# A retention layer and a mixture of experts in one kernel: row sums in other banks, silu ahead of the normalisation, a halved first normalisation, matmuls on zeros

## The diff under test

- `p_warm`: 24 matmuls of a 128x128 tile of zeros, at given places of the order.
- The row sums of sequences 0 and 1 go to the experts' banks, so that their scores wait for `state` and `silu` and not for `s2`. The row sums contract over 64 rows and not 128, into two banks, for every sequence.
- `a_weight` multiplies the outputs by silu(g) on VectorE before the normalisation's factor is there; `a_og` multiplies by that factor (GpSimd from sequence 2 on). It was factor times silu on GpSimd and then times the output on VectorE.
- The first sequence's normalisation (`osq`, `ms`, `tt`, `ln`, `rs`, `og`) works in two halves.
- `a_out` starts after two of four masks; the masks come in the order 2, 3, 0, 1.
- Sequence 0 attends only over itself, so its attention is its own value, copied by ScalarE; `b_prod` and `b_prodv` of sequence 1, `b_core` and `a_qkc` of sequences 0 and 1 go from GpSimd to VectorE. The softmax layout is head-major.
- `a_rstd` loads its table before its wait.
- `ORDER` is another list throughout.

```diff
+ROWSUMS_APART = 2
+HALVED = 1
+MASK_ORDER = (2, 3, 0, 1)
...
-        ps = [ctx.enter_context(nc.psum_tensor(f"bank{i}", [P, 512], F32)) for i in range(8)]
+        front = ctx.enter_context(nc.psum_tensor("bankf", [P, 2, 512], F32))
+        expert_banks = ctx.enter_context(nc.psum_tensor("bankm", [P, NM, 512], F32))
+        ps = [front[:, 0], front[:, 1]] + [ctx.enter_context(nc.psum_tensor(f"bank{i}", [P, 512], F32))
+                                           for i in range(2, 8 - NM)]
...
+        def rowsum_banks(i):
+            return expert_banks if i < ROWSUMS_APART else front
+
+        def norm_parts(i):
+
+            if i >= HALVED:
+                return [(slice(0, 2 * SLEN), k1[:])]
+            return [(slice(0, SLEN), k1[:, 0:SLEN]), (slice(SLEN, 2 * SLEN), m_banks[1][:, 0:SLEN])]
+
+        def norm_count(i, u=0):
+            return i + min(i, HALVED) + u + 1
...
@@ GpSimd
-            def a_weight(i):
-                eng.wait_ge(sem("rs"), i + 1)
-                eng.wait_ge(sem("silu"), i + 1)
-                eng.tensor_tensor(wgt[:], rs[:], silu[:, i % 2], ALU.mult).then_inc(sem("wgt"), 1)
+            def a_og(i):
+                if i < VECTOR_FIRST:
+                    return
+                eng.wait_ge(sem("rs"), norm_count(i))
+                eng.wait_ge(sem("wgt"), i + 1)
+                eng.tensor_tensor(og[:], wgt[:], rs[:], ALU.mult).then_inc(sem("og"), 1)
...
@@ ScalarE
             def a_rstd(i):
 
                 group = next(g for g in RSTD_GROUPS if g[0] == i)
+                exp_ln()
                 eng.wait_ge(sem("a_aggr"), NC * (group[-1] + 1))
                 if i == 0:
                     eng.wait_ge(sem("eps"), 2)
-                exp_ln()
...
             def b_kv(i):
                 eng.wait_ge(sem("qkv"), i + 1)
+                if i == 0:
+                    for c in range(NC):
+                        own = b_banks[i][:, c * QKV + D + KVD:(c + 1) * QKV]
+                        copy(aon[:, c].rearrange("p (r f) -> p r f", r=QPK),
+                             own.unsqueeze(1).to_broadcast([P, QPK, KVD]), "own_value")
...
@@ TensorE
+            def p_warm(i):
+
+                if i == 0:
+                    eng.wait_ge(sem("warm"), 1)
+                mm((b_banks[1] if NB > 1 else m_banks[2])[:, 0:P], warm[:], warm[:], start=True, stop=True)
...
             def a_rowsums(i):
                 eng.wait_ge(sem("qkc"), i + 1)
-                eng.wait_ge(sem("state"), i + 1)
+                if i >= ROWSUMS_APART:
+                    eng.wait_ge(sem("state"), i + 1)
+                    eng.wait_ge(sem("silu"), i + 1)
+                elif i >= 1:
+                    eng.wait_ge(sem("tt"), norm_count(i - 1, len(norm_parts(i - 1)) - 1))
                 for u in range(2):
-                    last = mm(f1[:, u * SLEN:(u + 1) * SLEN], same_head[:, u * P:(u + 1) * P], qkc[:],
+                    rows = slice(u * D // 2, (u + 1) * D // 2)
+                    last = mm(rowsum_banks(i)[:, u, 0:SLEN], same_head[rows, u * P:(u + 1) * P], qkc[rows, :],
                               start=True, stop=True)
                 last.then_inc(sem("rowsum"), 1)
 
             def a_scores(i):
                 eng.wait_ge(sem("qo"), i + 1)
-                eng.wait_ge(sem("silu"), i + 1)
-                eng.wait_ge(sem("s2"), i + 1)
+                if i < ROWSUMS_APART:
+                    eng.wait_ge(sem("state"), i + 1)
+                    eng.wait_ge(sem("silu"), i + 1)
+                else:
+                    eng.wait_ge(sem("s2"), i + 1)
...
             def a_out(i):
-                eng.wait_ge(sem("sm"), 4 * (i + 1))
+                eng.wait_ge(sem("sm"), 4 * i + 2)
+                eng.wait_ge(sem("state"), i + 1)
...
+            def a_out_rest(i):
+                eng.wait_ge(sem("sm"), 4 * (i + 1))
+                heads(i, range(4)).then_inc(sem("o"), 1)
...
@@ VectorE
+            def a_weight(i):
+                eng.wait_ge(sem("osq"), norm_count(i, len(norm_parts(i)) - 1))
+                eng.wait_ge(sem("silu"), i + 1)
+                tt_(wgt[:], k0[:], silu[:, i % 2], ALU.mult).then_inc(sem("wgt"), 1)
...
             def a_mask(i):
-                for r in range(4):
+                for r in MASK_ORDER:
...
             def a_og(i):
-                eng.wait_ge(sem("wgt"), i + 1)
-                tt_(og[:], k0[:], wgt[:], ALU.mult).then_inc(sem("og"), 1)
+                if i < VECTOR_FIRST:
+                    eng.wait_ge(sem("wgt"), i + 1)
+                    for u, (part, _) in enumerate(norm_parts(i)):
+                        eng.wait_ge(sem("rs"), norm_count(i, u))
+                        tt_(og[:, part], wgt[:, part], rs[:, part], ALU.mult).then_inc(sem("og"), 1)
```

More of the change, by code:

```diff
@@ L48 @@
[L48 to L57, removed]
@@ new lines @@
+a_stats:2 a_aggr:1 a_rowsums:0 a_mask:0 a_rstd:1 p_warm:13 a_s2:0 p_warm:14 p_warm:15 a_out:0 a_xh:1
+a_out_rest:0 a_stats:3 a_T:1 a_aggr:2 a_osq:0 p_warm:16 a_xh:2 a_ms:0 a_xT:1 a_weight:0 a_qk:1 a_tt:0 a_ln:0
+a_aggr:3 a_vmm:1 a_rotate:1 a_rs:0 p_warm:17 a_v:1 a_g:1 a_og:0 a_wo:0 a_rotated:1 a_tanh:1 a_silu:1 a_kT:1
+a_qo:1 p_warm:18 a_knat:1 a_x1:0 a_state_mm:1 b_stats:0 p_warm:19 b_aggr:0 a_state:1 b_rstd:0 a_kcum:1
+a_scores:1 b_core:0 a_qkc:1 b_T:0 a_mask:1 a_rowsums:1 b_l1T:0 p_warm:20 a_rstd:2 b_qkv:0 a_s2:1 a_out:1 b_kv:0
@@ new lines @@
+m_gelu_0:0 a_out_rest:2 a_aggr:6 c_ahead:0 c_where:0 b_core:1 a_T:3 m_fc2_0:0 c_onehot:0 a_xT:3 c_select:0
+c_half:0 a_osq:2 a_stats:7 c_rank:0 c_gsel:0 a_qk:3 c_gate:0 b_T:1 m_fc1_1:0 a_rotate:3 b_l1T:1 b_qkv:1
+m_gelu_1:0 a_ms:2 b_kv:1 a_aggr:7 a_rotated:3 a_weight:2 a_vmm:3 a_tt:2 m_fc2_1:0 m_acc_0:0 a_ln:2 a_kcum:3
+a_v:3 a_kT:3 m_fc1_2:0 b_prod:1 a_rs:2 a_qkc:3 a_knat:3 a_g:3 b_scores:1 a_og:2 b_max:1 a_state_mm:3 m_fc1_3:0
+m_gelu_2:0 m_acc_1:0 a_xh:4 a_tanh:3 a_wo:2 a_silu:3 m_fc2_2:0 a_state:3 a_x1:2 b_exp:1 a_rstd:4 a_rowsums:3
@@ new lines @@
+m_acc_2:0 a_qo:3 m_fc1_4:0 b_stats:2 a_s2:3 b_prodv:1 a_xh:5 a_scores:3 b_ao:1 m_fc1_5:0 m_gelu_3:0 b_sum:1
+m_gelu_4:0 b_norm:1 m_fc2_3:0 m_gelu_5:0 a_mask:3 b_aoT_mm:1 m_fc2_4:0 b_aoT:1 b_proj:1 a_T:4 a_out:3 b_aggr:2
+b_h1:1 b_rstd:2 c_stats:1 c_base:1 a_xT:4 a_out_rest:3 c_aggr:1 m_acc_3:0 a_xh:6 c_rstd:1 a_qk:4 a_osq:3
+c_core:1 a_ms:3 b_sub:2 a_rotate:4 b_core:2 c_T:1 m_fc1_6:0 c_x2T:1 c_logits:1 a_tt:3 a_rotated:4 a_vmm:4
+c_best:1 a_ln:3 a_weight:3 m_fc2_5:0 a_v:4 b_hid:2 c_where:1 a_rs:3 a_kcum:4 a_kT:4 a_g:4 a_knat:4 c_onehot:1
@@ new lines @@
+c_onehot:4 c_ahead:4 c_select:4 c_half:4 m_gelu_0:3 c_cum:4 c_gsel:4 c_rank:4 a_s2:7 m_fc2_0:3 c_gate:4 a_qo:7
+a_x1:6 b_stats:6 m_gelu_1:3 b_T:5 m_acc_0:3 a_scores:7 b_l1T:5 b_qkv:5 a_mask:7 m_fc2_1:3 b_kv:5 b_prod:5
+m_fc1_2:3 m_fc1_3:3 m_acc_1:3 m_gelu_2:3 m_fc1_4:3 b_scores:5 m_gelu_3:3 m_fc2_2:3 m_gelu_4:3 m_fc2_3:3
+m_fc2_4:3 b_max:5 m_acc_2:3 a_out:7 b_exp:5 b_prodv:5 b_sum:5 m_acc_3:3 m_fc1_5:3 m_acc_4:3 m_fc1_6:3 b_ao:5
+m_gelu_5:3 a_out_rest:7 m_gelu_6:3 m_fc1_7:3 a_osq:7 a_ms:7 b_norm:5 b_aggr:6 b_aoT_mm:5 a_weight:7 b_sub:6
@@ L205, in build @@
         eps = sb("eps", [P, 2])
+        warm = sb("warm", [P, P])
         x = sb("x", [P, NSEQ, NC, D])
@@ L407, in b_prod @@
             def b_prod(i):
+                if i < VECTOR_FIRST or i == 0:
+                    return
                 eng.wait_ge(sem("qkv_in_sb"), i + 1)
-                if i >= 1:
-                    eng.wait_ge(sem("sc"), NC * i)
+                if i >= 2:
+                    eng.wait_ge(sem("sc"), NC * (i - 1))
                 for c in range(NC):
@@ L414, in b_prodv @@
             def b_prodv(i):
-                eng.wait_ge(sem("b_exp"), i + 1)
-                if i >= 1:
-                    eng.wait_ge(sem("ao"), NC * i)
+                if i < VECTOR_FIRST or i == 0:
+                    return
+                eng.wait_ge(sem("b_exp"), i)
+                if i >= 2:
+                    eng.wait_ge(sem("ao"), NC * (i - 1))
                 for c in range(NC):
@@ L674, in a_scores, with heads @@
                                 done.then_inc(sem("scores"), 1)
+            def heads(i, hs):
+                for c in range(NC):
+                    for h in hs:
+                        u, r = h // 4, h % 4
+                        last = mm(k0[32 * r:32 * r + 32, u * SLEN + c * P:u * SLEN + (c + 1) * P],
+                                  v[:, i % 2, c, h * RV:(h + 1) * RV], sm[:, h // 2, c, h % 2, :],
+                                  start=False, stop=(c == NC - 1), skip_group_check=True)
+                return last
             def a_out(i):
-                eng.wait_ge(sem("sm"), 4 * (i + 1))
+                eng.wait_ge(sem("sm"), 4 * i + 2)
+                eng.wait_ge(sem("state"), i + 1)
                 for u in range(2):
@@ L680, in a_out @@
                        qk[:, i % 2, 0, P:SLEN], start=(u == 0), stop=False, skip_group_check=True)
-                for c in range(NC):
-                    for h in range(RH):
-                        u, r = h // 4, h % 4
```

(109 more changed lines are left out.)

190 lines of the change are left out of this document (93 added, 97 removed).

## The program it belongs to

```python
# x: (8, 256, 128); xn = layernorm(x)
q, k, v, g = xn @ wq, (xn @ wk) * 16 ** -0.5, xn @ wv, xn @ wg        # 8 heads; v and g have 256 columns
qr = q * cos + rotate(q) * sin;  kr = k * cos + rotate(k) * sin
qk = einsum("bhik,bhjk->bhij", qr, kr) * mask                         # causal decay
qk = qk / clip(abs(qk.sum(-1)), 1)
out = einsum("bhij,bhjd->bihd", qk, v)
out = out * rsqrt(mean(out * out, -1) + EPS)
x = x + (silu(g) * out) @ wo
# second block, with hidden = layernorm(x), the leading axis of 8 as the attended one
ln1 = layernorm(hidden) * w + b;  q, k, v = split(ln1 @ qkv_weight.T)  # 16 heads of 8, 4 key/value groups
attn = softmax(causal(q @ k.T * scale));  h1 = hidden + (attn @ v) @ proj_weight.T
ln2 = layernorm(h1) * w + b
p, i = top_k(softmax(ln2 @ router_weight), 2);  p = p / sum(p)
# per expert: gelu(tokens @ w1[e]) @ w2[e], weighted by p, up to 640 tokens an expert
return x + h1 + moe_out
```

## Where the time went without the edit

| | us |
|---|---|
| median of 3 runs | 242.62 (242.44 to 244.53) |
| the profiled execution | 242.57 |
| its span | 240.8 |
| TensorE busy | 216.7 (90%) |
| VectorE busy | 180.1 (75%) |
| ScalarE busy | 146.1 (61%) |
| GpSimd busy | 94.8 (39%) |

### One profiled run, no edit

The page is one execution under the profiler, slowest core; times in us unless marked ns, Lnnn a source line. Parts: engine busy times, 40 slices in busy tenths (PEclk is TensorE's granted clock), DMA queues, the critical chain, the costliest instruction groups (busy, mean ns, idle before and its releaser), DMA issues.

```text
span 240.8 us, 4945 instructions
## 1 busy us (share of the span) xinstructions
PE 216.7 (90%) x1744; PEld 183.6 (76%) x1744; DVE 180.1 (75%) x543; ACT 146.1 (61%) x268; POOL 94.8 (39%) x121
## 2 busy tenths in 40 slices
PE   0677868899999999989999999999999989989995
PEld 0456545688887878877888889998798869879994
DVE  1466788695989789899996998697749864895533
ACT  2162763778868756946973876586746465827431
POOL 0021345334558642528623850582465136521000
PEclk9977999999999999999999999999999999999999
DMA  6992000000000000000000000000000000000000
GB/s 178 292 319 57 4 0 0 4 0 3 0 3 3 0 25 0 3 1 3 1 0 25 0 0 4 22 3 0 22 3 1 23 0 4 22 3 0 23 3 22
DMA packets 8073, 6.46 MB, mean 27 GB/s; under 512 B 752, under 2 KB 7152, under 8 KB 8048
## 3 DMA queue, kind: packets, MB, share of 16 engines
q1 hardware_dynamic: 8048, 6.14, 8.8%
HBM read 5.09 MB, written 1.05 MB: 25 GB/s over the span
## 4 chain that ended last, share of the span: by engine, by line
PE 54%; DVE 16%; issue 14%; POOL 9%; ACT 4%; DMA 1%; DVEq 0%; POOLq 0%; ACTq 0%
PE bank L773 16%; PE bank L784 13%; POOL prod L293 5%; PE bank L672 3%; DVE ao L930 3%; PE bank L621 3%; PE bank L699 3%; PE bank L638 2%; DVE res L1036 2%; PE bank L684 2%; ACT L445 2%; POOL qk L369 2%; PE bank L629 1%; PE bank L691 1%; DVE sm L866 1%
## 5 line engine op out<-in xcount | busy, mean ns | idle before, releaser
L773 PE MATMUL bank<-x2T,w 128*128 128x256 f32 x256 | 64.4, 386 | 1.6 <-DVE res L1036 1.6
L784 PE MATMUL bank<-w,hT 128*128 128x128 f32 x512 | 64.7, 277 | 0.0
L784 PEld LDWEIGHTS bank<-w,hT 128*128 128x128 f32 x512 | 61.7, 192 | 3.0 <-issue 1.1
L583 ACT ACTIVATE hT<-bank 128x512 f32<-128x512 f32 x64 | 37.5, 598 | 23.6 <-PE bank L773 23.5
L773 PEld LDWEIGHTS bank<-x2T,w 128*128 128x128 f32 x256 | 45.3, 190 | 8.1 <-DVE res L1036 3.1
L1036 DVE SCALAR_TENSOR_TENSOR res<-bank,gate,res 128x128 f32<-128x128 f32 x128 | 38.4, 341 | 16.7 <-PE bank L784 15.4
L445 ACT ACT_TABLE_LOAD x36 | 46.2, 1283 | 4.4 <-DVE mv L812 3.7
L293 POOL TENSOR_TENSOR prod<-qkv 128x128 f32<-128x128 f32 (+7 forms) x16 | 22.3, 1413 | 36.6 <-ACT qkv L455 36.6
L866 DVE TENSOR_TENSOR sm<-bank,con 128x512 f32<-128x512 f32 x32 | 19.9, 683 | 5.1 <-PE bank L672 5.0
L301 POOL TENSOR_TENSOR prodv<-attn_exp,qkv 128x128 f32<-128x128 f32 (+7 forms) x16 | 18.7, 1188 | 9.2 <-ACT attn_exp L551 9.2
L376 POOL TENSOR_TENSOR qkc<-qk,kcum 128x256 f32<-128x256 f32 x8 | 5.8, 730 | 31.0 <-DVE kcum L852 31.0
(11 more groups left out here) (109 smaller groups left out, 378.8 us busy)
## 6 DMA issues: line engine op xcount, KB each, us to landing
x<-in_x SPq DMA_DIRECT2D x8, 128.0 KB, 4.3
w<-in_w SPq DMA_DIRECT2D x1, 1024.0 KB, 5.8
out<-res SPq DMA_DIRECT2D x8, 128.0 KB, 1.8
con<-in_consts SPq DMA_DIRECT2D x1, 512.0 KB, 4.2
con<-in_consts SPq DMA_DIRECT2D x1, 256.5 KB, 4.3
con<-in_consts SPq DMA_DIRECT2D x1, 256.0 KB, 4.4
rcon<-in_rconsts SPq DMA_DIRECT2D x1, 132.0 KB, 2.9
wqk<-in_wqk SPq DMA_DIRECT2D x1, 128.0 KB, 2.2
```

The lines of the kernel that those rows point to most:

```text
L583: eng.activation(hT[:, n % NM], m_banks[n % NM][:].rearrange("p (t n) -> p t n", t=NF), ACT.Gelu_apprx_tanh).then_inc(sem("gelu"), 1)
L773: last = mm(m_banks[n % NM][:, t * SLEN:(t + 1) * SLEN], w1[:, e, t * P:(t + 1) * P], x2T[:, i], start=True, stop=True)
L784: last = mm(m_banks[n % NM][:, c * D:(c + 1) * D], hT[:, n % NM, t, c * P:(c + 1) * P], w2[:, e, t], start=(t == 0), stop=(t == NF - 1))
```

## On the chip

New time over old: 0.9554, so faster.

The changed kernel takes 232.61 us (median of 4 runs, 232.39 to 232.9); beside it the kernel before took 243.47 us (242.44 to 244.53). The ratio is 0.9554, with a 95% interval of 0.95 to 0.9608: 4.5% faster. The profiled execution took 232.53 us with a span of 230.7 us. Executions more than 1.5% above the fastest of their kernel are left out of every ratio given here, so a ratio can lie nearer to 1 than the two medians beside it.

What follows compares the result with a forecast made beforehand. TensorE was taken to bound the kernel from the first expert matmul on; 242.6 us less 5.5 us of idle and 4 us of slow matmuls in the front gave 233 us, with 228 to 239 us in 8 cases of 10.

Steps and rivals of the forecast that it cites:

- What bounds: From the first expert matmul at 48.15 us on, TensorE bounds the kernel: busy 184.44 of 193 us, idle 8.6 us.
- The front, as a list of causes: First 48 us: earlier table load (1.28 us), faster query/key matmuls, scores not awaiting squares, silu product off-chain, less first-sequence attention.
- the gate matmuls ahead of the state: In the first-sequence chain of the front, gate matmuls come before the state; no separate size given.
- The size of the front: First x1, at 32.00 us before, some 10 us earlier; the expert phase starts perhaps 13 us earlier.
- Idle time against slow matmuls: Of the front's 15.7 us TensorE idle, 5 to 6 go; slow matmuls in the first 24 us give about 4 us.
- the clock's share: In the first 24 us, about 4 us from slow matmuls; zeros were to keep the clock up for query/key matmuls.
- The stretch behind the front: Behind 48 us, TensorE's 8.6 us of idle were left as they are.
- The other side: VectorE releases more TensorE waits, 24 added matmuls block real ones: 10 us new idle and filler, 243.5 us; no separate chance.

## Review

### Why the prediction was right

The forecast was 233 us, with 228 to 239; measured were 232.6 us beside 243.5 us. The main cause of the gain is the shorter chain ahead of the first expert matmul. That matmul begins at 40.6 us where it began at 48.0 us, 7.4 of the 10.1 us by which the profiled span shrank. In the stretch behind it, 2.7 us shorter, TensorE is busy for 1.3 us less and idle for 1.4 us less. The mechanism was forecast; that the number came out within 0.4 us is partly luck, since two misses cancel. By the forecast the matmul comes 13 us earlier and only 9.5 us reach the end, so that the stretch behind it grows by 3.5 us; it came 7.4 us earlier and the stretch shrank.

- **What bounds.** That TensorE bounds the kernel from the first expert matmul on holds. Eight of the ten kernels that differ from the changed one in a single part have that matmul 0 to 5.7 us later and 190.1 to 190.7 us from there to the end (190.1 in the changed kernel), so the end moved along. The exceptions are the two that put waits into the later sequences: silu multiplied behind the normalisation (193.6 us) and the masks in the old order (192.2 us).
- **The front, as a list of causes.** Each piece that was undone alone cost time; the gate matmuls ahead of the state were not. Undone alone in the changed kernel: scores that wait for the squares of the row sums cost 4.5 us, the first sequence's softmax 2.1 us, the zeros 1.5 us, the table load behind its wait 1.1 us. With the table load back the end came 1.1 us later for a load of 1.28 us. The Trainium skill, "ScalarE: Activation LUTs", under "What ACT_TABLE_LOAD costs", adds a drain of about 1380 ns to the load of about 1283 ns for each switch. The trace agrees with the load and shows no second cost of that size in this spot.
- **The size of the front.** I said that the first expert matmul would come some 13 us earlier; it was 7.4. The first x1, the first sequence's output of the retention block, did come 9.0 us earlier (10 said). What failed is the stretch from there to the first expert matmul, which was to shrink and grew from 16.0 to 17.6 us, although the softmax is gone from it. Up to the first sequence's last factor (`cr`, by which its tokens are scaled before the routing) it did shrink, from 13.4 to 12.2 us. But ScalarE has that factor ready at 35.15 us, and VectorE's product that needs it starts at 38.19 us; before, it started at once:

```profile
34.95 0.20 ACT L609 ACTIVATE cr<-cln 128x2 f32<-128x2 f32 x1
37.25 0.69 DVE L921 SCALAR_TENSOR_TENSOR silu<-th,bankf 128x512 f32<-128x512 f32 x1 [0.62 <-ACT th L522]
37.86 0.42 DVE L1000 TENSOR_TENSOR x<-bank,x 128x256 f32<-128x256 f32 x1
38.19 0.59 DVE L1096 TENSOR_SCALAR core<-h,cmv,cr 128x128 f32<-128x128 f32 x2
```

It stands in VectorE's order behind silu of sequence 2, which waits for a table load and a tanh, and behind x1 of sequence 1. A chain freed of work was held by the order of another sequence's work.

- **Idle time against slow matmuls.** The sum took 5.5 us of idle and 4 us of slow matmuls from the front, 9.5 in all. Without the zeros, which blur the count, TensorE's busy time fell from 216.7 to 212.8 us and its idle time from 24.1 to 19.5 us, so 3.9 and 4.6 us; the zeros give 1.6 us more of span. The sizes are near, the places and reasons are not. Ahead of the first expert matmul the idle time fell from 15.7 to 12.5 us, 3.2 us where I said 5.5, and the other 1.4 us lie behind it, where I said none. The fall in busy time is not all the clock. The row sums, in two halves of 64 rows, went from 9.2 to 5.6 us, counted by themselves (matmuls of neighbouring groups overlap, so less of it shows in the total), and I had passed them over; putting them back to 128 rows cost 1.2 us of the end. The query and key, value and gate matmuls, of the same shape as before, went from 28.7 to 27.3 us, and with the zeros to 25.8 us. So the slow matmuls gave about 3 us and not 4, and the zeros, to which I gave the clock's share, 1.5 us of the end. In the kernel before the granted clock was 0.72 from 12 to 24 us, in the changed one without zeros 1.00; no run shows which part of the change did that.
- **The stretch behind the front.** I left its 8.6 us of idle as they are (8.4 by the span's end). They are not fixed. Silu multiplied behind the normalisation cost 4.5 us in all, 3.5 of them behind the first expert matmul, where VectorE then waits for GpSimd and TensorE waits 1.6 us more for the experts' banks to be emptied. The old order of the masks cost 3.8 us, 2.1 of them there. Together these prices are more than the 2.7 us by which the stretch shrank; what stands against them stays open. The stretch also holds 26 of TensorE's 1509 instructions fewer, and the row sums are 0.6 us of it.
- **The other side.** VectorE as releaser of more waits and zeros in the way did not outweigh the gain in the changed kernel. Waits of TensorE for VectorE did appear with the new code in the old order: 257.5 us, 8.1 us of them for masks. So such waits were a real danger, but the cause that I named for them, the new order, was the wrong one: there the new order is what keeps the kernel from them.

The pieces undone one by one add up to more than the gain (1.5 + 1.2 + 4.5 + 1.1 + 4.5 + 0.4 + 2.1 + 3.8 = 19.1 us against 10.9 us). They were taken out of an order made for them, so each number is the price of leaving the piece out there, not its worth in the kernel before; zeros put into the kernel before took it to 0.9936 of its time, with an interval of 0.9886 to 0.9986. Not undone in any run were the move of `b_prod`, `b_prodv`, `b_core` and `a_qkc` of the first sequences from GpSimd to VectorE and the head-major softmax, and the new order was not tried with the old code.

### What to carry to other kernels

In a pipeline with one bounding engine, measure two things: when its steady work starts, and how long it needs from there; each change then falls into one or both. When a chain is shortened, look in each engine's order for what stands ahead of the freed instruction, since that may now end last. And an issue order belongs to the waits in the code: change one without the other and the result can be slower than either.

### What the runs showed that I had not expected

- The granted clock reads 1.00 in the first 12 us of kernels without zeros, while four 128x256 instructions take 2.08 us there and 1.13 us four microseconds later. The durations show the slow level, the clock column does not. The Trainium skill, "TensorE: Matmul & The Clock Gate", under "What's actually happening", has the engine start at the lower of its two levels; the durations agree with that, the column does not show it.
- The clock can fall again in the middle. When the scores of the first two sequences waited for the squares, TensorE was busy for 3.84 of 6 us, and a granted clock of 0.61 followed for 6 us. A low busy time alone does not tell it: the kernel before was busy for 3.58 us from 30 to 36 us and read 1.00 there and after. It differed between executions of one kernel: with nine zeros the runs took 232.47 to 235.06 us, and the slowest, the one profiled, read 0.64 from 12 to 18 us. The wide spread of the kernel before (239.9 to 245.9 us) is not explained by that column: of its executions with a mean granted clock of 1.000 the fastest took 239.87 us and the slowest 244.51 us.
- Two matmuls over 64 rows each (four instructions), into two banks, took 0.70 us together where those over 128 rows took 1.13 us, although one instruction takes near 0.4 us in both.

Not tried: the first sequence's product of `c_core` ahead of sequence 2's silu in VectorE's order. By the trace up to 3 us of the front lie there, which other waits of the same stretch may take.
